# A decoder layer and a cross-attention layer: one exponential moved in ScalarE's order, one group of key copies moved in SP's order

## The chip, the cores and the metric

The kernel runs on one core of a Trainium2 chip. The metric is the device time of one execution in microseconds; several executions are timed and their median is given. One execution is recorded by the hardware profiler, and all rows below come from it. The engines are PE (TensorE, matrix products and transposes into PSUM), ScalarE (ACT, activations and copies), DVE (VectorE), POOL (GpSimd) and SP, which here only issues DMAs. Each works through its own instructions in order and waits on semaphores for the others.

## The reference

The input is x (32 sequences of 56 tokens, 128 wide) and a context (32 x 1500 x 128). Layer 0 is a decoder layer with 16 heads of 8:

```
h = layernorm(x);  q, k, v = split(h @ wqkv)
r = x + softmax(causal, padded(q k^T * 128**-0.5)) v @ wproj + b
kv = layernorm(ctx) @ ed_wkv;  q2 = layernorm(r) @ ed_wq
r = r + softmax(q2 k2^T * 128**-0.5) v2 @ ed_wproj + b
r = r + relu(layernorm(x) @ w1 + b1) @ w2 + b2
```

Layer 1 is a second cross-attention of r over the same context, without a layernorm of the context, with its own projections and biases, and a layernorm of the sum at the end:

```
out = layernorm(r + softmax((r Wq + bq)(ctx Wk + bk)^T / sqrt(8)) (ctx Wv + bv) @ Wo + bo)
```

## The kernel before

The program runs in stages, one behind the other with a barrier between: setup; projections and feed-forward; self-attention; cross-attention of layer 0; what follows it; cross-attention of layer 1; what follows it. The order of the work within a stage is written out by hand, one function per engine and step, and counts on semaphores tie the engines together.

**Self-attention** works on 16 pairs of sequences. In step p the engines are at different pairs. PE (`tensor_step`) transposes the probabilities of pair p in four groups (`turn_probabilities`, L710), projects the output of pair p - 1 (`project_out`, L719), transposes the normalised rows of pair p - 2 (`transpose_xhat`, L726), scores pair p + 2 (`score`, L693 and L698), projects the queries of pair p - 2 (L743) and multiplies the probabilities of pair p with the values (`weigh_values`, L735). The four groups of transposes use two PSUM banks in turn: the third may start when ScalarE has read the first (`p_read`). ScalarE (`scalar_step`) reads the weighed values of pair p - 1 (L669), stages queries (L647), reads the four groups of pair p (`read_probabilities`, L663), makes the exponential of pair p + 1 (`exponential`, L657), applies the gain of pair p - 2 (L676), reads its queries and stages values (L652). DVE (`vector_step`) normalises pair p - 2 (`xhat`, L602), sums the exponentials of pair p + 1 (`denominators`, L607 and L610), adds the residual of pair p - 1 and shifts the scores of pair p + 2 by their maximum (`shift`, L622 and L626). POOL divides the probabilities of pair p + 1 by their sums (`divide`, L577), builds the blocked keys of pair p + 3 (L569, two instructions) and makes the reciprocal deviation of pair p - 1 (L589), which the next step's `xhat` needs. Pairs 0 to 14 are each followed by another pair, so in steps 0 to 14 both the reads and the exponential occur.

**The cross loops** run over 32 items (one sequence each). For an item the context is transposed (L1067), keys are projected (`project_keys`, L1081) and split by ScalarE and DVE into a high part `k_hi` (`high_keys`, L1036) and a rest `k_lo` (`low_keys`, L978). A first pass of scores finds row maxima (`score_for_max`, L1100, read by DVE at L987). For the second pass SP copies `k_hi`, `k_lo` and `k_hi` again from on-chip memory into the operand `k_op` (`copy_keys`, L908, twelve DMAs of 32 partitions x 6000 B), and the queries' parts into `q_parts` (`copy_queries`, L918, twelve small DMAs). Scores (`score`, L1124), exponential (L1020) and weighted sums (L1140) follow in twelve tiles. PE's step b works on the scores of item b, the maxima of item b + 1 and the first keys of item b + 2. `k_hi` and `k_lo` exist once, so `high_keys(q, 0)` and `low_keys(q, 0)` wait until all copies of item q - 1 have landed. The context is loaded by `load` (L153, one DMA of 125 partitions x 6144 B) into one of two buffers.

In layer 0 DVE makes layernorm statistics of the context; its program ahead of the loop ends with the statistics of item 2 (`row_statistics(2, 0)`, L161, waiting for that load) and then `low_keys(1, 0)` and `low_keys(1, 1)`. In layer 1 the raw context is transposed and there are no statistics.

SP's queue ahead of the loop is, before the change: (layer 1: loads 0 and 1), queries 0, queries 1, load 2, keys 0, (layer 1: load 3). In layer 0 load 2 waits for `normed`, in layer 1 loads 2 and 3 wait for the transposes of items 0 and 1. In the loop (`sync_step`) SP does for step b: load b + 3 (layer 0), keys b + 1, queries b + 2, and in layer 1 load b + 4. The wait of keys 0 is on `k_lo` of item 0, and its lines are

```
sp.wait_ge(m["k_hi_done"], 3 * (q + 1))
sp.wait_ge(m["k_lo_done"], 3 * (q + 1))
```

Of the kernel before, what the change touches and what calls it, by code (L numbers as in the profile page):

```python
# [532 lines left out]
def self_attention(nc, s, own, ps, inputs, c0):  # L533
# [110 lines left out]
    def stage_queries(act, j, u):  # L644

        act.wait_ge(*m.done("scored", j - 2))
        nc.scalar.activation(q_pair[u][:, :, 0:T], qT[:, bass.ds(j * PT, PT)].rearrange("p (w t) -> p w t", t=T),  # L647
                             ACT.Copy).then_inc(m["q_staged"], 1)

    def stage_values(act, j, u):  # L650
        act.wait_ge(*m.done("weighed", j - 2))
        nc.scalar.activation(v_pair[u][:, :, :], v_all[:, bass.ds(2 * j, 2), :], ACT.Copy  # L652
                             ).then_inc(m["v_staged"], 1)

    def exponential(act, j, u):
        act.wait_ge(*m.done("shifted", j))
        nc.scalar.activation(probs[u][:, :, :], scores[u][:, :, :], ACT.Exp).then_inc(m["exped"], 1)  # L657

    def read_probabilities(act, j, u):
        act.wait_ge(*m.done("weighed", j - 2))  # L660
        for k in range(TJ):
            act.wait_ge(*m.part("p_turned", j, k + 1))
            nc.scalar.activation(probsT[u][:, TH * k:TH * k + TH, :].rearrange("p h n -> p (h n)"),  # L663
                                 ps[0:T, k % 2, :], ACT.Copy).then_inc(m["p_read"], 1)

    def read_weighed(act, j, u):
        act.wait_ge(*m.done("weighed", j))
        act.wait_ge(*m.done("projected", j - 2))
        nc.scalar.activation(wT[u][:, :, :, :].rearrange("p k w t -> p w k t"),  # L669
                             ps[:, 6, :].rearrange("p (w k t) -> p w k t", w=2, k=GH)[:, :, :, 0:T],  # L670
                             ACT.Copy).then_inc(m["weighed_read"], 1)

    def gain(act, j, u):
        act.wait_ge(*m.done("transposed", j))
        act.wait_ge(*m.done("q_projected", j - 2))
        nc.scalar.activation(h2T[u][:, :], ps[:, 3, 0:PT], ACT.Identity, bias=s["cols"][:, LN2_B:LN2_B + 1],  # L676
                             scale=s["cols"][:, LN2_G:LN2_G + 1]).then_inc(m["h2_done"], 1)

    def high_queries(act, j, u):
        act.wait_ge(*m.done("q_projected", j))  # L680
        act.wait_ge(*m.done("q_lo_done", j - 2))
        nc.scalar.activation(q32[u][:, :], ps[:, 2, 0:PT], ACT.Copy, scale=SCALE[0]).then_inc(m["q32_done"], 1)
        act.wait_ge(*m.done("q32_done", j))
        nc.scalar.activation(s["q_hi"][:, bass.ds(j * PT, PT)], q32[u][:, :], ACT.Copy).then_inc(m["q_hi_done"], 1)
# [92 lines left out]
    def scalar_step(act, p, u, has):  # L777
        if has(-1):
            read_weighed(act, p - 1, 1 - u)
        if has(3):  # L780
            stage_queries(act, p + 3, 1 - u)
        if has(0):
            read_probabilities(act, p, u)
        if has(1):
            exponential(act, p + 1, 1 - u)
        if has(-2):
            gain(act, p - 2, u)
            high_queries(act, p - 2, u)
        if has(2):
            stage_values(act, p + 2, u)  # L790
# [23 lines left out]
    with nc.Block() as block:  # L814
        @block.vector
        def _(dve):
            run_steps(dve, vector_step, -3, (2, NP - 4), NP + 2, NP)

        @block.gpsimd
        def _(pool):  # L820
            run_steps(pool, gpsimd_step, -3, (2, NP - 4), NP + 2, NP)

        @block.scalar
        def _(act):
            run_steps(act, scalar_step, -3, (2, NP - 4), NP + 2, NP)

        @block.tensor
        def _(pe):
            run_steps(pe, tensor_step, -3, (2, NP - 4), NP + 2, NP)
# [3 lines left out]
def cross_attention(nc, s, own, ps, ctx, layer, c0):  # L833
# [51 lines left out]
    def slot(b, k):  # L885

        return PROLOGUE_SLOTS + ITEM_SLOTS * b + k

    def tile_slot(b, n, kind):

        if kind == "full":
            return slot(b, TILE_SLOT[n]), TILE_SLOT[n] % 2
        if kind == "no context":
            return slot(b, NO_CTX_SLOT[n]), NO_CTX_SLOT[n] % 2
        return slot(b, n) - 2, n % 2


    def load(sp, q, u):
        load_context(nc, sp, ctx, raw[u], q, m[f"loaded{u}"])

    def copy_keys(sp, q, u, first):
        sp.wait_ge(m["k_hi_done"], 3 * (q + 1))
        sp.wait_ge(m["k_lo_done"], 3 * (q + 1))
        if not first:
            sp.wait_ge(m["slot_read"], slot(q - 2, TILE_SLOT[NT - 1]) + 1)
        for part, src in enumerate((k_hi, k_lo, k_hi)):
            for g in range(G):
                sp.dma_start(k_op[u][32 * part:32 * part + 32, g, :].bitcast(F32),  # L908
                             src[32 * g:32 * g + 32, :].bitcast(F32)).then_inc(m["copied"], 16)

    def copy_queries(sp, q, u, first):

        if not first:
            sp.wait_ge(m["q_op_done"], G * (q - 1))
        for part, src in enumerate((s["q_hi"], s["q_hi"], s["q_lo"])):
            for g in range(G):
                rows = src[32 * g:32 * g + 32, bass.ds(q * T, T)]
                sp.dma_start(q_parts[u][32 * part:32 * part + 32, g, :],  # L918
                             rows if part == 2 else rows.bitcast(F32)).then_inc(m[f"q_copied{u}"], 16)
# [95 lines left out]
    def exponential(act, b, u, n, kind, first):  # L1015
        act.wait_ge(m["scored"], NT * b + n + 1)
        if n >= NB or not first:
            act.wait_ge(m["summed"], NT * b + n + 1 - NB)
        k = tile_slot(b, n, kind)[1]
        nc.scalar.activation(probs[(NT * u + n) % NB][:, :].rearrange("p (a n) -> p a n", a=2),  # L1020
                             ps[0:JP, 2 * k:2 * k + 2, 0:2 * GT], ACT.Exp).then_inc(m["slot_read"], 1)
# [248 lines left out]
    def sync_step(sp, b, u, first, kind, more):  # L1270
        if layer == 0 and more:
            sp.wait_ge(m["normed"], b + 2)
            load(sp, b + 3, 1 - u)
        if kind != "last":
            copy_keys(sp, b + 1, 1 - u, first)
        if kind == "full":
            copy_queries(sp, b + 2, u, False)

    def load_after_transposes(sp, q, u):

        sp.wait_ge(m["transposed"], 2 * (q - 1))
        load(sp, q, u)
# [4 lines left out]
    def kind_of(b):  # L1287

        return "last" if b == B - 1 else "no context" if b == B - 2 else "full"

    with nc.Block() as block:
        @block.sync
        def _(sp):
            if layer == 1:
                load(sp, 0, 0)
                load(sp, 1, 1)
            copy_queries(sp, 0, 0, True)
            copy_queries(sp, 1, 1, True)
            if layer == 0:
                sp.wait_ge(m["normed"], 1)  # L1300
                load(sp, 2, 0)
            else:
                load_after_transposes(sp, 2, 0)
            copy_keys(sp, 0, 0, True)
            if layer == 1:
                load_after_transposes(sp, 3, 1)
            for b in range(0, LOOPED.start):
                sync_step(sp, b, b % 2, b == 0, "full", True)
                if layer == 1:
                    load_after_transposes(sp, b + 4, b % 2)  # L1310
            with sp.Fori(LOOPED.start, LOOPED.stop, 2) as b:
                for u in range(2):
                    sync_step(sp, b + u, u, False, "full", True)
                    if layer == 1:
                        load_after_transposes(sp, b + u + 4, u)
            for b in range(LOOPED.stop, B):
                sync_step(sp, b, b % 2, False, kind_of(b), b + 3 < B)
                if layer == 1 and b + 4 < B:
                    load_after_transposes(sp, b + 4, b % 2)
# [410 lines left out]
```

## Time and profile before

| | us |
|---|---|
| median of 3 runs | 1858.46 |
| lowest and highest | 1855.91, 1859.75 |
| the profiled execution, time | 1854.12 |
| the profiled execution, span | 1852.4 |
| PE, DVE, ACT, POOL busy | 1687.1, 1320.8, 1149.7, 628.7 |

All times in rows are microseconds from the start of the span. The granted clock of PE is given as a share of full speed: 1.00 is 2.4 GHz and 0.50 is 1.2 GHz. The self-attention lies at about 78 to 230 us, the cross loop of layer 0 begins at about 232 and that of layer 1 at about 1043 us.

### The profile page before, as it was taken

What the parts mean: (1) busy time and instruction counts of PE and PEld (TensorE: products, weight loads), DVE (VectorE), ACT (ScalarE), POOL (GpSimd) and SP (SyncE); (2) the same over time, 40 slices, a digit from 0 to 9 for tenths busy, and PEclk for the clock granted to TensorE, in tenths of its full rate; (3) what the DMA queues carried; (4) which work ended last, traced back from release to release, by engine and by line L of the source; (5) the groups of instructions that cost most, each with busy time, mean ns of one, the idle gap of its engine ahead of it and who ended that gap; (6) DMA issues with size and microseconds to landing.
All of it is one profiled execution on the core that took longest, in us unless ns stands there. A gap on an engine that the chain in (4) does not pass through costs nothing. (4 is left out here: it accounts for less than half of the span.)

```text
span 1852.4 us, 57224 instructions
## 1 busy us (share of the span) xinstructions
PE 1687.1 (91%) x20868; PEld 1354.9 (73%) x20868; DVE 1320.8 (71%) x3011; ACT 1149.7 (62%) x1501; POOL 628.7 (34%) x577
## 2 busy tenths in 40 slices
PE   4688759999999999999997579999999999999994
PEld 4544438888888888888886458888888888888874
DVE  3566458888888888888873357777777777777755
ACT  2255546666666666666665546666666666666662
POOL 1377534454555555555530211111111111111103
PEclk9899879999999999999998789999999999999998
DMA  3000045665555565656650256666666666666630
GB/s 91 1 0 0 1 85 134 137 142 138 140 140 139 141 140 139 140 139 141 139 111 18 57 124 141 140 140 139 139 139 139 139 138 139 140 139 142 133 65 21
DMA packets 92241, 206.97 MB, mean 112 GB/s; under 512 B 53532, under 2 KB 59452, under 8 KB 92156
## 3 DMA queue, kind: packets, MB, share of 16 engines
q1 hardware_dynamic: 90188, 204.85, 49.7%
q10 hardware_dynamic: 1968, 0.96, 0.3%
q8 instruction: 56, 0.92, 0.2%
q14 instruction: 29, 0.24, 0.0%
HBM read 51.83 MB, written 0.92 MB: 28 GB/s over the span
## 5 line engine op out<-in xcount | busy, mean ns | idle before, releaser
L987 DVE TENSOR_REDUCE c_part_max<-ps 128x1 f32<-128x500 f32 x1344 | 828.7, 671 | 240.2 <-PE ps L1100 231.0
L1020 ACT ACTIVATE c_probs<-ps 125x896 f32<-125x896 f32 x768 | 700.8, 917 | 219.6 <-PE ps L1124 137.8
L1124 PEld LDWEIGHTS ps<-c_q_op,c_k_op 103*125 103x125 f32 x3072 | 431.4, 190 | 164.2 <-issue 79.1
L1124 PE MATMUL ps<-c_q_op,c_k_op 103*125 103x224 f32 x3072 | 483.6, 287 | 37.1 <-issue 28.1
L1100 PE MATMUL ps<-c_k_hi,c_q_blk 128*128 128x500 f32 x1344 | 503.1, 444 | 3.6 <-DVE c_k_lo L978 1.4
L936 POOL TENSOR_TENSOR c_q_op<-c_q_parts,quad_mask 96x224 fp32r<-96x224 f32 x256 | 135.3, 558 | 869.0 <-DMA c_q_parts<-oT_all 625.4
L1140 PE MATMUL ps<-c_probs,c_v_op 125*32 125x168 f32 (+1 forms) x12288 | 323.9, 262 | 0.0
L1140 PEld LDWEIGHTS ps<-c_probs,c_v_op 125*32 125x32 f32 x12288 | 284.3, 110 | 43.1 <-ACT c_probs L1020 14.8
L1100 PEld LDWEIGHTS ps<-c_k_hi,c_q_blk 128*128 128x128 f32 x1344 | 226.2, 190 | 77.2 <-DVE c_part_max L987 53.1
L1081 PE MATMUL ps<-c_ctxT,wk 128*128 128x500 f32 x384 | 198.8, 603 | 0.5 <-ACT c_ctxT L1027 0.5
L1112 PE MATMUL ps<-wv,c_ctxT 128*125 128x128 f32 x1536 | 194.0, 276 | 0.0
L1112 PEld LDWEIGHTS ps<-wv,c_ctxT 128*125 128x125 f32 x1536 | 183.3, 188 | 10.5
L1050 ACT ACTIVATE c_v_op<-ps 125x1024 f32<-125x1024 f32 (+1 forms) x128 | 104.3, 817 | 101.2 <-PE ps L1112 101.2
L1027 ACT ACTIVATE c_ctxT<-ps 128x1000 f32<-128x1000 f32 x64 | 64.4, 1006 | 155.5 <-PE ps L1067 155.5
L978 DVE SCALAR_TENSOR_TENSOR c_k_lo<-ps,cols,c_k_hi 128x500 fp32r<-128x500 f32 x96 | 70.9, 739 | 60.6 <-ACT c_k_hi L1036 59.1
L926 POOL TENSOR_TENSOR c_q_blk<-q_hi,head_mask 128x896 fp32r<-128x896 f32 x64 | 108.1, 1689 | 8.0 <-PE ps L1100 8.0
L180 POOL TENSOR_TENSOR c_rstd<-c_ve,minus_half 125x12 f32<-125x12 f32 x32 | 72.6, 2270 | 88.4 <-DVE c_ve L173 88.3
L958 POOL TENSOR_TENSOR c_xhat<-c_raw,c_mv 125x1536 f32<-125x1536 f32 x31 | 85.7, 2765 | 4.3
L962 POOL TENSOR_TENSOR c_xhat<-c_xhat,c_rstd 125x1536 f32<-125x1536 f32 x31 | 85.5, 2757 | 2.4
L161 DVE BATCH_NORM_STATS2 c_stats<-c_raw 125x6 f32<-125x128 f32 x384 | 82.3, 278 | 3.1 <-DMA c_raw<-in_ctx_dram 3.1
L1002 DVE TENSOR_TENSOR c_q_op<-ps,ident 7x896 fp32r<-7x896 f32 x64 | 69.3, 1083 | 21.0 <-PE ps L1106 17.6
L978 DVE SCALAR_TENSOR_TENSOR c_k_lo<-ps,kv_bias,c_k_hi 128x500 fp32r<-128x500 f32 x96 | 67.6, 730 | 17.8 <-ACT c_k_hi L1036 16.5
(141 smaller groups left out, 1367.4 us busy)
## 6 DMA issues: line engine op xcount, KB each, us to landing
c_k_op<-c_k_hi SPq DMA_DIRECT2D x512, 187.5 KB, 5.4
c_raw<-in_ctx_dram SPq DMA_DIRECT2D x64, 750.0 KB
c_k_op<-c_k_lo SPq DMA_DIRECT2D x256, 187.5 KB, 5.3
c_q_parts<-q_hi SPq DMA_DIRECT2D x512, 7.0 KB, 4.0
c_q_parts<-oT_all SPq DMA_DIRECT2D x256, 7.0 KB, 2.7
x_all<-in_x_dram SPq DMA_DIRECT2D x1, 896.0 KB, 4.8
out_dram<-p_yb SPq DMA_DIRECT2D x8, 112.0 KB, 1.8
w<-in_L_xattn_ff_w_dram ACTq DMA_DIRECT2D x1, 256.0 KB, 7.1
```

Source lines behind the costliest of these rows:

```text
L926: nc.gpsimd.tensor_tensor(q_blk[u][:, :, :], qT.unsqueeze(1).to_broadcast([C, H, T]), s["head_mask"][:, :].unsqueeze(2).to_broadcast([C, H ...
L936: nc.gpsimd.tensor_tensor(q_op[u][0:96, g, :, :], parts.unsqueeze(1).to_broadcast([96, GH, T]), s["quad_mask"][0:96, :].unsqueeze(2).to_br ...
L958: nc.gpsimd.tensor_tensor(xhat[u][:, :, :], raw[u][:, :, :], mv[u][:, :, 0:1].to_broadcast([JP, NT, C]), ALU.subtract).then_inc(m["centred ...
L978: nc.vector.scalar_tensor_tensor(out=k_lo[:, JB * a:JB * a + JB], in0=ps[:, 4 + a, 0:JB], scalar=k_bias, in1=k_hi[:, JB * a:JB * a + JB].b ...
L987: nc.vector.tensor_reduce(part_max[:, i // 3, i % 3:i % 3 + 1], ps[:, 4 + i % 3, 0:JB], AX.X, ALU.max).then_inc(m["max_done"], 1)
L1020: nc.scalar.activation(probs[(NT * u + n) % NB][:, :].rearrange("p (a n) -> p a n", a=2), ps[0:JP, 2 * k:2 * k + 2, 0:2 * GT], ACT.Exp).th ...
L1050: nc.scalar.activation(v_op[u][:, 8 * part:8 * part + tiles, 0:H * VH].rearrange("p n (h e) -> p n h e", e=VH)[:, :, :, 0:D], ps[0:JP, 2 * ...
L1081: nc.tensor.matmul(ps[:, 4 + a, 0:JB], wk[:, :], ctxT[:, JB * a:JB * a + JB], start=True, stop=True).then_inc(m["k_projected"], 1)
L1100: nc.tensor.matmul(ps[:, 4 + a, 0:JB], rows, k_hi[:, JB * a:JB * a + JB], start=True, stop=True).then_inc(m["max_scored"], 1)
L1112: mm = nc.tensor.matmul(ps[0:JP, 2 * k + n // 4 - 2 * part, C * (n % 4):C * (n % 4) + C], ctxT[:, JP * n:JP * n + JP], wv[:, :], start=Tru ...
L1124: mm = nc.tensor.matmul(ps[0:JP, 2 * k + g // 2, GT * (g % 2):GT * (g % 2) + GT], k_op[u][:, g, JP * n:JP * n + JP], q_op[u][:, g, :, :].r ...
L1140: mm = nc.tensor.matmul(ps[32 * g:32 * g + 32, 7, c0:c1], v_op[u][:, n, GH * VH * g + v0:GH * VH * g + v0 + 32], probs[(NT * u + n) % NB][ ...
```

## The change

In the self-attention ScalarE makes the exponential of pair p + 1 ahead of the four reads of pair p, instead of behind them. In SP's program ahead of both cross loops the key copies of item 0 stand directly behind the queries of item 0, ahead of the queries of item 1 and the load of item 2 (in layer 1 ahead of the load of item 3 as before). Nothing is added or removed.

```diff
@@ -779,10 +779,10 @@
             read_weighed(act, p - 1, 1 - u)
         if has(3):
             stage_queries(act, p + 3, 1 - u)
+        if has(1):
+            exponential(act, p + 1, 1 - u)
         if has(0):
             read_probabilities(act, p, u)
-        if has(1):
-            exponential(act, p + 1, 1 - u)
         if has(-2):
             gain(act, p - 2, u)
             high_queries(act, p - 2, u)
@@ -1295,13 +1295,13 @@
                 load(sp, 0, 0)
                 load(sp, 1, 1)
             copy_queries(sp, 0, 0, True)
+            copy_keys(sp, 0, 0, True)
             copy_queries(sp, 1, 1, True)
             if layer == 0:
                 sp.wait_ge(m["normed"], 1)
                 load(sp, 2, 0)
             else:
                 load_after_transposes(sp, 2, 0)
-            copy_keys(sp, 0, 0, True)
             if layer == 1:
                 load_after_transposes(sp, 3, 1)
             for b in range(0, LOOPED.start):
```

## Rows read from the trace of the kernel before

**Rows 1.** Page, part 1: busy us, share of span, instructions.

```profile
PE 1687.1 (91%) x20868; PEld 1354.9 (73%) x20868; DVE 1320.8 (71%) x3011; ACT 1149.7 (62%) x1501; POOL 628.7 (34%) x577
```

**Rows 2.** Waits, 90 to 225 us: total us, times, longest.

```profile
PE ps L710 <- ACT a_probsT L663: 10.7, 15, 0.9
...
PE ps L726 <- DVE a_xhat L602: 5.2, 9, 1.2
...
PE ps L710 <- POOL a_probs L577: 3.6, 3, 1.5
```

**Rows 3.** Timeline of PE, self-attention: start us, us, instruction, idle before.

```profile
169.76 1.08 PE L710 MATMUL ps<-ident,a_probs 128*56 128x128 f32 x8 [0.83 <-ACT a_probsT L663]
...
174.86 1.07 PE L735 MATMUL ps<-a_probsT,a_v_pair 56*32 56x256 f32 x16
...
177.82 1.08 PE L710 MATMUL ps<-ident,a_probs 128*56 128x128 f32 x8 [0.91 <-ACT a_probsT L663]
```

**Rows 4.** Timeline of ScalarE (ACT), the same step.

```profile
169.03 1.06 ACT L663 ACTIVATE a_probsT<-ps 56x512 f32<-56x512 f32 x2
...
171.37 0.94 ACT L657 ACTIVATE a_probs<-a_scores 128x896 f32<-128x896 f32 x1
```

**Rows 5.** Timeline of PE, layer 0, first score.

```profile
273.98 1.15 PE L1124 MATMUL ps<-c_q_op,c_k_op 103*125 103x224 f32 x4 [10.95 <-issue]
```

**Rows 6.** Timeline of PE, layer 1, first score.

```profile
1085.36 1.15 PE L1124 MATMUL ps<-c_q_op,c_k_op 103*125 103x224 f32 x4 [9.49 <-issue]
```

**Rows 7.** Timelines of DVE: the shift, first step and a later one.

```profile
96.19 1.09 DVE L626 TENSOR_TENSOR a_scores<-ps,a_negmax 128x896 f32<-128x896 f32 x1
...
167.71 1.09 DVE L626 TENSOR_TENSOR a_scores<-ps,a_negmax 128x896 f32<-128x896 f32 x1
```

**Rows 8.** Timeline of PE, third transposes of the first step.

```profile
96.83 1.08 PE L710 MATMUL ps<-ident,a_probs 128*56 128x128 f32 x8 [0.40 <-ACT a_probsT L663]
```

**Rows 9.** Windows, self-attention: busy us by engine, PEclk, DMA share, GB/s.

```profile
101.40:102.70 1.30, 0.00 (x0) 0.03 (x1) 1.26 (x2) 1.03 (x3) 1.30 (x2) 1.00 0.00 0
211.90:215.30 3.40, 1.79 (x22) 0.80 (x20) 2.12 (x6) 2.25 (x5) 1.10 (x1) 1.00 0.00 0
215.40:222.10 6.70, 5.63 (x25) 4.22 (x25) 0.98 (x3) 2.76 (x5) 2.01 (x5) 0.50 0.00 0
```

**Rows 10.** Timeline of SP (DMA issues), layer 0.

```profile
247.50 0.47 SPq L153 DMA_DIRECT2D c_raw<-in_ctx_dram  x1
248.09 2.43 SPq L908 DMA_DIRECT2D c_k_op<-c_k_hi  x4
...
256.40 0.47 SPq L153 DMA_DIRECT2D c_raw<-in_ctx_dram  x1
```

**Rows 11.** Windows at the cross loops, DMA share and GB/s last.

```profile
249.00:262.00 13.00, 10.78 (x40) 5.61 (x38) 11.42 (x20) 4.53 (x5) 6.83 (x7) 0.91 1.01 177
264.00:273.00 9.00, 0.00 (x0) 0.00 (x0) 2.39 (x12) 0.00 (x0) 0.00 (x0) 0.64 0.32 78
...
1045.00:1056.00 11.00, 4.49 (x16) 3.27 (x17) 0.00 (x0) 5.02 (x4) 1.51 (x1) 0.54 0.36 139
```

**Rows 12.** Timeline of DVE, layer 0.

```profile
243.56 2.41 DVE L978 SCALAR_TENSOR_TENSOR c_k_lo<-ps,kv_bias,c_k_hi 128x500 fp32r<-128x500 f32 x3 [5.82 <-ACT c_k_hi L1036]
...
263.97 2.42 DVE L161 BATCH_NORM_STATS2 c_stats<-c_raw 125x6 f32<-125x128 f32 x12 [3.15 <-DMA c_raw<-in_ctx_dram]
274.76 1.38 DVE L978 SCALAR_TENSOR_TENSOR c_k_lo<-ps,kv_bias,c_k_hi 128x500 fp32r<-128x500 f32 x2 [8.37 <-ACT c_k_hi L1036]
```

**Rows 13.** Page, part 6: KB each, median us from issue to landing.

```profile
c_q_parts<-oT_all SPq DMA_DIRECT2D x256, 7.0 KB, 2.7
```

**Rows 14.** Timeline of SP, layer 1: key copies of two items.

```profile
1059.52 2.55 SPq L908 DMA_DIRECT2D c_k_op<-c_k_hi  x4
...
1089.77 2.46 SPq L908 DMA_DIRECT2D c_k_op<-c_k_hi  x4
```

**Rows 15.** Timeline of ScalarE, layer 1: high keys of item 2.

```profile
1106.20 0.68 ACT L1036 ACTIVATE c_k_hi<-ps,cols 128x500 fp32r<-128x500 f32 x1
```

## The prediction

> **What bounds the kernel now.** I read the page first, then the waits and timelines of the three stretches the diff touches, then the granted clock and DMA share by windows. TensorE (PE) is busy for 91% of the span [rows 1], but a share says nothing about one stage.
>
> In the self-attention the waits say what holds PE [rows 2]: it waits 15 times, 10.7 us in all, for ScalarE's probability reads (L663), 5.2 us for `xhat` and 3.6 us for POOL's divided probabilities. The timeline shows the first of these inside a step [rows 3]: the third group of transposes starts at 169.76 after 0.83 us of idling, because bank 0 must be read first. ScalarE reads it at 169.03 [rows 4], and the exponential that the change moves starts only at 171.37, behind all four reads. Step to step PE advances 8.06 us (169.76 to 177.82). PE's own order sets this loop, and ScalarE's first read of a pair ends a wait in every step.
>
> At both ways into the cross loops PE stands still: 10.95 us until 273.98 in layer 0 [rows 5] and 9.49 us until 1085.36 in layer 1 [rows 6]. The operation behind each wait is the first score, which needs item 0's key copies.
>
> **The exponential.** It is not removed; its 0.94 us [rows 4] go ahead of the first read. Consecutive ScalarE operations overlap a little, so I take 0.87 us. In the step shown its input is ready in time: DVE's shift ends at 167.71 + 1.09 = 168.80 [rows 7], ScalarE is free at 169.03 [rows 4]. So in each of the steps 0 to 14 the read, and PE's next transposes, come 0.87 us later; nothing covers that, since PE already waits there: 15 x 0.87 = 13.1 us. In step 0 the shift ends only at 97.28 [rows 7], so the exponential runs to 98.2 and the transposes of 96.83 [rows 8] start near 98.95: 2.1 us late, 1.2 more than the rule. Cost 14.3 us.
>
> What it gives back: the pair's sum, reciprocal and division start some 3 us earlier in the step. That removes PE's wait for divided probabilities (3.6). POOL's work after the division (the blocked keys, the reciprocal deviation) comes earlier too, and with it `xhat`; PE needs it no sooner, so that wait goes as well (5.2). Both at most in full: 8.8 us [rows 2]. Net 14.3 - 8.8 = +5.5.
>
> One thing more: just before the end of the stage PE was busy for 1.79 of 3.4 us and its granted clock then fell to 0.50, 1.2 GHz, for 6.7 us with 5.63 us of work [rows 9]. A wait for POOL that now goes stood there. At 2.4 GHz that work would be up to 2.8 us shorter; ScalarE's reads lie between, so I take 1.6. Stage: +3.9, bounds +2.7 and +5.5 (nothing else in the rows covers the 0.87; if it were wholly hidden, -8.8).
>
> **Layer 0.** SP's queue is in order. Before: second queries, load of item 2 (247.50), key copies (248.09 to 256.40), next load [rows 10]. The load has 125 partitions of 6 KB, 768 KB; the twelve key copies 32 partitions each, 2.30 MB. Loads alone run at 139 GB/s with a DMA share of 0.36; with the copies 177 GB/s at 1.01; at the end the copies alone crawl at 78 GB/s with 0.32 [rows 11]. So a load uses about 5 of the 16 DMA engines (0.32 to 0.36 of them), and copies behind it finish late on those five.
>
> After: the copies wait for `k_lo`, done at 243.56 + 2.41 = 245.97 [rows 12], and issue until 254.3 (8.3 us as before [rows 10]). At 177 GB/s 2.30 MB take 13 us and so are down by about 261, when PE is still projecting item 1's keys (free at 273.98 - 10.95 = 263.03 [rows 5]). The wait of 10.95 us at the score is gone. The second queries are wanted by `expand_queries(1)` at the head of POOL's step 0 and by `read_sums(1)`; behind it on POOL stand the query blocks of item 2 and the normalising of item 2, which needs its statistics anyway, and their products are read a step later, so that delay costs nothing.
>
> But what is late next? The twelve query copies (8.3 us, as the twelve key copies) come behind, and the load of item 2 is issued at 262.6 instead of 247.50. DVE's program has item 2's statistics ahead of `low_keys(1, 0)`, and they wait for that load [rows 12]. Alone the load takes 768 KB / 139 GB/s = 5.5 us plus 2.7 us, the page's time to landing for the smallest copies [rows 13]: 270.8 us. Statistics 2.42, so `k_lo` of item 1 starts at 273.2 against 274.76 [rows 12], and PE's maximum scores, which need it, stall until then. Gain 1.5 us, not 10.95. Bounds: with landing at once (5.5) 4.2; with the 16.5 us that the load took before (247.50 to 263.97), a loss of 6.8; there it shared the engines with 2.3 MB of copies, here with nothing, so the near end.
>
> **Layer 1.** Raw context goes straight to PE, and no statistics wait. Copies issue from about 1059 [rows 14], land near 1059 + 13 + 2.7 = 1075, and PE, free at 1085.36 - 9.49 = 1075.9 [rows 6], starts at once: 9.5 us earlier. But the loads of items 2 and 3 now follow at 1059 + 8.3 + 8.3 = 1075.6, and item 1's copies 4.4 us after the step's start (1089.77 - 1085.36 [rows 6, 14]), at 1080.3. They fall on the loads. Data flow from about 1077; by 1081.4 0.62 of 1.54 MB are in. Then eleven engines' copies (1.58 MB at 177 less the load's 55 GB/s [rows 11]; 55 is 768 KB in the 14 us or so of before) take 13.0 us, in which 0.71 MB of load pass; the rest takes 1.4 us and the five engines' copies (0.72 MB at 78 GB/s) 9.2 us: done at 1105.0, landed near 1106. ScalarE needs them for `high_keys(2, 0)`, which ran at 1106.20 [rows 15], with the step's last exponential behind it in its queue and the next scores behind that. Gain 0.2 us; bounds 9.5 (no hold-up) and -2 (the estimate 2.2 us short).
>
> **Sum.** 3.9 - 1.5 - 0.2 = +2.2 us. The profiled execution has a span of 1852.4 us and a time of 1854.12, some 1.7 us around the span; the median 1858.46 is 4.3 us above that, and the steps hold in either. Predicted 1858.46 + 2.2 = 1860.7. Faster or slower here means beyond 0.2%, 3.7 us, about what a measurement of this kernel can tell from no change.
>
> **Rivals.**
> (A) The forecast: chance 0.47, own range 1856 to 1865.
>
> (B) The clock falls inside the self-attention loop. PE's wait before the third group grows from 0.83 to 1.7 us in every step. An idle 1.30 us was taken at a granted 1.00 (101.40 to 102.70), but after the stretch with 1.79 us busy of 3.4 the clock fell [rows 9]; a step of after has a stretch much like it around the wait. A fall costs up to half of the work done under it: 5.63 us for the one shown, so 2.8; where it ends sooner 1.5. Two falls decide (+5.2 or more); four give 2.2 + 4 x 1.7 = +9, 1867; one in each second step +14, 1872. For it: the row of the fall. Against it: the row of 101.40, which kept 1.00. The Trainium skill ("TensorE: Matmul & The Clock Gate", A second HAM failure mode: psum-queue depth-cycling) speaks against the change: short idling between groups of matmuls, often repeated, makes the clock go back and forth; by that rule the sum would be the +14 us. The trace bears it out so far only at the stage's end. Chance 0.38 for B, the slow side.
>
> (C) The key copies bring what PE waited: statistics and loads don't bind. Then 3.9 - 10.95 - 9.49 = -16.5, 1842; with layer 1 alone 3.9 - 1.5 - 9.5 = -7.1, 1851. It needs the second items' copies to be down 7 us sooner than the 78 GB/s row lets them. Chance 0.10.
>
> (D) The moved exponential costs PE nothing, and only the waits of 8.8 us go: -8.8 - 1.7 = -10.5, 1848. It contradicts the 15 waits for L663. Chance 0.05.
>
> **Numbers.** A gives same 0.37, slower 0.09, faster 0.01; B slower 0.33, same 0.05; C faster 0.08, same 0.02; D faster 0.05. Faster 0.14, same 0.44, slower 0.42. The range 1853 to 1869 leaves out most of C and D (0.10) and B's far end (0.08).
>
> **What the profile after would show.** PE's wait for L663 near 1.7 us a step, 24 to 26 us in all; no wait for POOL's probabilities, next to none for `xhat`; steps of about 8.65 us; a granted clock of 1.00 through the loop (A) or 0.50 in pieces (B). In layer 0 PE no longer waiting at L1124 but at L1100 for `k_lo`, DVE idling at L161 for the load until about 271. In layer 1 the first score near ten us sooner, and ScalarE waiting some 8 us for the copies at L1036 one item later. Wrong would be the prediction if that last wait is short (faster) or the clock falls (slower).

## The result and the profile after

The changed kernel takes 1868.83 us (median of 5 runs, 1864.41 to 1876.87), the kernel before 1857.38 in the same session: ratio 1.0065, 95% interval 1.0035 to 1.0095, so it is slower by more than the noise. The forecast was 1860.7 and no measurable change; the time lies at the upper end of its range, beside rival B's 1867. The profiled execution has a span of 1863.7 us and a time of 1865.38, 11.3 us of span more than before.

To see where they arose I divided each span at the same instructions: the first score of the self-attention (SA), its last query projection (L743), the third L1106 of a cross loop (the maxima of item 2) and the first context transposes of layer 1. "Entry" is the way to the third L1106, in layer 0 from that last query projection and in layer 1 from those first transposes; "rest of loop 1" runs from there to the last L1106. "At clock 0.50" is the part of the stage in which the profile records a granted clock of 0.50.

| us | SA | of it at clock 0.50 | entry, layer 0 | rest of layer 0 and between | entry, layer 1 | rest of loop 1 |
|---|---|---|---|---|---|---|
| before | 147.47 | 17.9 | 91.01 | 731.34 | 77.95 | 662.15 |
| after | 153.51 | 30.6 | 89.32 | 731.79 | 82.91 | 663.64 |
| difference | +6.0 | +12.7 | -1.7 | +0.5 | +5.0 | +1.5 |

The remaining columns lie between 727 and 733 and between 662 and 664 in all kernels of this study but one. The rest of loop 1 is 663.45 us also with the exponential alone, where SP's order is that of before, so its +1.5 is not put down to the key copies. What is to be explained is +6.0 (forecast +3.9), -1.7 (forecast -1.5) and +5.0 (forecast -0.2).

**Self-attention.** The waits of PE from 90 to 235 us, against [rows 2]:

```profile
PE ps L710 <- ACT a_probsT L663: 26.3, 16, 2.1
...
PE ps L726 <- DVE a_xhat L602: 1.3, 1, 1.3
```

POOL's probabilities are no longer waited for, `xhat` once, and the wait for the first read has grown from 10.7 to 26.3 us (25.9 up to 225 us, where the window of [rows 2] ends). The timeline of ScalarE shows why, as [rows 4] did: the exponential now stands ahead of the read.

```profile
185.02 0.94 ACT L657 ACTIVATE a_probs<-a_scores 128x896 f32<-128x896 f32 x1
185.86 1.06 ACT L663 ACTIVATE a_probsT<-ps 56x512 f32<-56x512 f32 x2
```

The timeline of PE, first two steps around a fall of the clock, then one at full clock:

```profile
158.71 1.88 PE L710 MATMUL ps<-ident,a_probs 128*56 128x128 f32 x8 [1.67 <-ACT a_probsT L663]
160.39 1.83 PE L719 MATMUL ps<-wproj_heads,a_wT 128*112 128x128 f32 x8
...
168.52 1.60 PE L710 MATMUL ps<-ident,a_probs 128*56 128x128 f32 x8 [1.75 <-ACT a_probsT L663]
...
186.58 1.08 PE L710 MATMUL ps<-ident,a_probs 128*56 128x128 f32 x8 [1.75 <-ACT a_probsT L663]
...
188.37 0.26 PE L726 MATMUL ps<-ident,a_xhat 112*128 112x112 f32 x1
188.40 0.65 PE L693 MATMUL ps<-a_bias,a_ident_r 128*128 128x448 f32 x2
...
194.76 1.08 PE L710 MATMUL ps<-ident,a_probs 128*56 128x128 f32 x8 [1.67 <-ACT a_probsT L663]
```

Two things are to be seen. The step from 186.58 to 194.76 takes 8.18 us, hardly more than the 8.06 of [rows 3], though its wait is 0.8 us longer. That step is no exception: between 120 and 210 us the steps of the kernel before take 7.73 to 8.65 us, 8.14 in the mean, and those of the changed kernel at full clock, from 116 to 203 us, 8.18 to 8.26. And the step that starts at 158.71 takes 9.81, since the eight transposes last 1.88 us instead of 1.08. Four steps of the loop are that long (9.6 to 9.9 us), and a fifth fall, at 100.6, lies in the first step (8.64 us). The windows ahead of and behind two falls:

```profile
120.00:123.90 3.90, 2.53 (x28) 1.49 (x26) 3.09 (x5) 2.75 (x7) 3.27 (x5) 1.00 0.00 0
124.50:127.90 3.40, 3.40 (x17) 3.14 (x16) 0.64 (x3) 1.33 (x4) 2.84 (x2) 0.50 0.02 5
154.60:158.50 3.90, 2.44 (x28) 1.47 (x26) 3.18 (x5) 2.84 (x8) 3.18 (x5) 1.00 0.00 0
158.70:162.00 3.30, 3.29 (x16) 3.00 (x17) 0.76 (x2) 1.53 (x3) 2.43 (x2) 0.50 0.00 0
```

PE was busy for 2.5 of 3.9 us at 1.00, and the work after the long wait then ran at 0.50, 1.2 GHz. The kernel before has no such fall between 96 and 215 us; its fall at 215.3 [rows 9], at the end of the stage, is gone.

**Layer 0.** Timelines of SP, DVE and PE, in this order, against [rows 5, 10, 12]; the stage starts 6.7 us later here (last query projection at 235.54 instead of 228.89):

```profile
253.48 2.43 SPq L908 DMA_DIRECT2D c_k_op<-c_k_hi  x4
...
269.81 1.12 SPq L153 DMA_DIRECT2D c_raw<-in_ctx_dram  x2
```

```profile
278.58 2.42 DVE L161 BATCH_NORM_STATS2 c_stats<-c_raw 125x6 f32<-125x128 f32 x12 [10.32 <-DMA c_raw<-in_ctx_dram]
280.91 2.01 DVE L978 SCALAR_TENSOR_TENSOR c_k_lo<-ps,kv_bias,c_k_hi 128x500 fp32r<-128x500 f32 x3
```

```profile
268.83 1.78 PE L1124 MATMUL ps<-c_q_op,c_k_op 103*125 103x224 f32 x4
...
281.69 0.78 PE L1100 MATMUL ps<-c_k_hi,c_q_blk 128*128 128x500 f32 x1 [9.85 <-DVE c_k_lo L978]
```

The wait at the score is gone and stands one instruction group later, at L1100, behind DVE's statistics of a load that is issued 22 us later than before. Without the shift the load is issued at 263.1 (forecast 262.6) and `k_lo` starts at 274.2 (forecast 273.2, before 274.76).

**Layer 1.** Timelines of PE, ScalarE and SP, against [rows 6, 14, 15]; the stage starts 5.4 us later here:

```profile
1080.76 0.80 PE L1124 MATMUL ps<-c_q_op,c_k_op 103*125 103x224 f32 x4
...
1116.05 1.15 PE L1124 MATMUL ps<-c_q_op,c_k_op 103*125 103x224 f32 x4 [14.17 <-ACT c_probs L1020]
```

```profile
1114.43 0.68 ACT L1036 ACTIVATE c_k_hi<-ps,cols 128x500 fp32r<-128x500 f32 x1 [14.25 <-DMA c_k_op<-c_k_hi]
```

```profile
1081.74 0.86 SPq L153 DMA_DIRECT2D c_raw<-in_ctx_dram  x2
1084.06 2.42 SPq L908 DMA_DIRECT2D c_k_op<-c_k_hi  x4
```

The first score comes 10.0 us sooner in the stage. Then ScalarE waits 14.25 us for item 1's key copies, PE behind it. The two loads went out 2.3 us ahead of these copies. The windows of that stretch, and the first 7.4 us of PE behind the wait:

```profile
1082.90:1097.70 14.80, 14.22 (x178) 12.19 (x177) 11.30 (x19) 9.28 (x12) 3.76 (x5) 1.00 0.91 171
1097.70:1102.60 4.90, 4.18 (x24) 2.69 (x22) 3.55 (x6) 2.36 (x3) 0.00 (x0) 1.00 0.42 129
1102.60:1113.00 10.40, 0.00 (x0) 0.00 (x0) 0.00 (x0) 0.00 (x0) 0.00 (x0) 0.57 0.33 79
...
1116.05:1123.44 7.39, 7.39 (x112) 5.71 (x112) 2.06 (x3) 4.33 (x6) 3.75 (x5) 0.65 0.43 120
```

The trace's records of single rows say who moves in each: the 250 rows of both loads (6144 B each) run from 1082.9 to 1102.8; of the 384 rows of the copies (6000 B each) 264 run until 1097.7, none until 1102.6, and the last 120 from 1102.6 to 1113.0 at 79 GB/s and a DMA share of 0.33. 120 is 5/16 of 384: as if five engines took their part of the copies only when the loads were done. The Trainium skill ("DMA: Bandwidth & Descriptors", Why a DMA increments its semaphore by 16 and not by 1) says that a DMA uses the largest number of engines up to 16 that divides its slowest dimensions; 125 partitions give 5, and the share of 0.33 and the 120 rows agree, and so does the share of 0.31 of the two loads of layer 0 in this kernel, while no key copies move:

```profile
276.00:278.50 2.50, 0.00 (x0) 0.00 (x0) 0.00 (x0) 0.00 (x0) 0.00 (x0) 0.50 0.31 130
```

### The profile page after: what moved, and what is told of

It is laid out like the page before. It is cut to its first block and busy times, and to the rows that moved or that the text cites. A ratio compares the mean times of both kernels' runs of the same rounds, so it can differ in the third digit from the quotient of the medians.

```text
span 1863.7 us, 57224 instructions
## 1 busy us (share of the span) xinstructions
PE 1687.2 (91%) x20868; PEld 1358.4 (73%) x20868; DVE 1315.7 (71%) x3011; ACT 1149.2 (62%) x1501; POOL 628.3 (34%) x577
## 5 line engine op out<-in xcount | busy, mean ns | idle before, releaser
L1100 PE MATMUL ps<-c_k_hi,c_q_blk 128*128 128x500 f32 x1344 | 503.2, 444 | 13.7 <-DVE c_k_lo L978 11.5
L1140 PEld LDWEIGHTS ps<-c_probs,c_v_op 125*32 125x32 f32 x12288 | 284.5, 111 | 43.1 <-ACT c_probs L1020 14.7
L1100 PEld LDWEIGHTS ps<-c_k_hi,c_q_blk 128*128 128x128 f32 x1344 | 226.2, 190 | 87.9 <-DVE c_part_max L987 53.5
L1112 PEld LDWEIGHTS ps<-wv,c_ctxT 128*125 128x125 f32 x1536 | 183.0, 188 | 10.3
L161 DVE BATCH_NORM_STATS2 c_stats<-c_raw 125x6 f32<-125x128 f32 x384 | 82.3, 277 | 10.3 <-DMA c_raw<-in_ctx_dram 10.3
L1036 ACT ACTIVATE c_k_hi<-ps,cols 128x500 fp32r<-128x500 f32 x96 | 65.5, 682 | 27.3 <-DMA c_k_op<-c_k_hi 17.8
```

Of the source, the lines that this page charges most:

```text
L1100: nc.tensor.matmul(ps[:, 4 + a, 0:JB], rows, k_hi[:, JB * a:JB * a + JB], start=True, stop=True).then_inc(m["max_scored"], 1)
L1112: mm = nc.tensor.matmul(ps[0:JP, 2 * k + n // 4 - 2 * part, C * (n % 4):C * (n % 4) + C], ctxT[:, JP * n:JP * n + JP], wv[:, :], start=Tru ...
L1140: mm = nc.tensor.matmul(ps[32 * g:32 * g + 32, 7, c0:c1], v_op[u][:, n, GH * VH * g + v0:GH * VH * g + v0 + 32], probs[(NT * u + n) % NB][ ...
```

## The experiments

My theory after the result had two parts. In the self-attention the longer wait lets the clock fall; the wait itself costs next to nothing. In layer 1 item 1's copies stand behind two loads on a few engines. Rivals: the wait itself costs the time; the copies are slow wherever the loads stand.

| kernel | SA | at 0.50 | entry 0 | entry 1 | median us | ratio to before, 95% |
|---|---|---|---|---|---|---|
| exponential alone | 153.30 | 30.4 | 92.00 | 77.81 | 1861.54 | 1.0018 (1.0001 to 1.0036) |
| keys alone | 148.60 | 25.7 | 89.65 | 83.34 | 1860.34 | 1.0014 (0.9995 to 1.0033) |
| load 3 after keys 0 | 146.82 | 20.5 | 78.31 | 74.36 | 1840.73 | 0.9921 (0.9889 to 0.9952) |
| load 3 after keys 1 | 148.82 | 25.9 | 79.96 | 70.43 | 1846.61 | 0.9938 (0.9914 to 0.9963) |
| exponential between reads | 136.97 | 11.6 | 80.09 | 75.26 | 1830.36 | 0.9859 (0.9836 to 0.9882) |
| exponential first, filler | 146.12 | 13.0 | 89.35 | 83.38 | 1859.26 | 1.0020 (1.0005 to 1.0035) |
| statistics behind | 153.40 | 30.5 | 87.29 | 83.16 | 1865.77 | 1.0054 (1.0036 to 1.0073) |
| load 3 in queries 1 | 148.71 | 22.4 | 77.67 | 73.50 | 1840.02 | 0.9917 (0.9893 to 0.9940) |
| after, cut loads | 153.43 | 30.5 | 86.15 | 67.61 | 1844.03 | 0.9939 (0.9917 to 0.9962) |
| before, cut loads | 147.47 | 17.9 | 81.23 | 73.29 | 1838.46 | 0.9901 (0.9883 to 0.9920) |
| between, after's order, cut | 137.04 | 11.8 | 87.54 | 71.96 | 1833.16 | 0.9866 (0.9843 to 0.9888) |
| between, load 3 after keys 0, cut | 137.33 | 17.9 | 78.18 | 66.26 | 1817.59 | 0.9793 (0.9772 to 0.9814) |

**The exponential alone.** SP's order as before; `scalar_step` as in the change.

> The moved exponential alone; SP's order as in the kernel before. Theory (the clock): all that the self-attention lost comes from this edit, and it comes from the granted clock falling to 0.50 inside the loop, some five times at about 1.5 us each. Then the last project_queries of the self-attention stands 5.5 to 6.5 us later than in the kernel before, steps at full clock take 8.2 us, five or so take 9.7, both ways into the cross loops are as before, and the time is 5 to 7 us above it. Rival (the wait alone): every step is longer by the 0.87 us of the exponential, 8.6 to 8.7 us, at a clock of 1.00 throughout, and the stage is 3.9 us longer. Second rival (the loss lies in the cross loops): within 1 us of the kernel before.

The self-attention takes 153.30 us with five falls and four long steps, the entries stay within 1 us of before: the theory's picture. The median is only 3.7 us above before, less than the 5 to 7 expected from one profile. Over 12 executions the mean clock lies between 0.962 and 0.968 and the time between 1870 and 1856, the lowest time at the highest clock; the kernel before varies as much (0.962 to 0.969, 1867 to 1854). That the number of falls differs between executions is a guess, since only one was profiled.

**The keys alone.** The self-attention as before, SP's order as in the change.

> The moved key copies alone, in both layers; the self-attention as in the kernel before. Theory: layer 0 gives back 1.5 us (the stop moves from the score to DVE's statistics of item 2, which wait for the later load), layer 1 loses some 5 us (item 1's copies meet the loads of items 2 and 3 and ScalarE waits 14 us for them), sum +3.5 to +4.5 us. Rival (that what layer 1 lost was brought by the different phase of the longer self-attention): layer 1 near the forecast of -0.2 us, sum -2 to 0 us.

Layer 0 gives back 1.4 us and layer 1 loses 5.4, as in the changed kernel: the loss in layer 1 does not come from the longer self-attention. The median is 2.5 us above before (3.5 to 4.5 expected), and the interval includes no change. The two edits by themselves add up to 0.32% where both together measured 0.65%; the intervals are wide enough for them to add up.

**Load 3 after keys 0.** Here and in the next run the exponential stands as before.

```diff
             copy_queries(sp, 0, 0, True)
-            copy_queries(sp, 1, 1, True)
 ... load 2, then:
             copy_keys(sp, 0, 0, True)
-            if layer == 1:
+            if layer == 0:
+                sp.wait_ge(m["normed"], 2)
+                load(sp, 3, 1)
+            else:
                 load_after_transposes(sp, 3, 1)
+            copy_queries(sp, 1, 1, True)
```

(and `sync_step` of step 0 leaves out load 3 in layer 0)

> Without the moved exponential. In both layers SP's order is queries of item 0, load of item 2, key copies of item 0, load of item 3, queries of item 1. Theory (collision of loads and copies, and lateness of the load): the load of item 2 is down before the copies start, so in layer 0 statistics of item 2 wait for nothing and the first maximum scores of item 1 run near 267 us where the kernel before has 275.86; in layer 1 item 1's copies meet no load, are down some 15 us after their first issue, and ScalarE's 14 us wait is gone. Some 9 us gained in each layer, at most 2 to 3 us of it lost again to the load of item 3 on the tail of item 0's copies: 14 to 18 us faster than the kernel before. Rival (item 1's copies take 25 us or more wherever the loads stand): in layer 1 the long wait stays, and only layer 0 gains, 5 to 9 us.

14.7 us faster by the ratio; entry 0 is 12.7 us shorter, where the first maxima of item 1 run at 265.19. Layer 1 gains only 3.6: the 14 us wait is gone, but the first score still waits, here and in the run with load 3 in queries 1 (the timelines of PE, one kernel each):

```profile
1068.87 1.15 PE L1124 MATMUL ps<-c_q_op,c_k_op 103*125 103x224 f32 x4 [4.41 <-issue]
```

```profile
1069.00 1.15 PE L1124 MATMUL ps<-c_q_op,c_k_op 103*125 103x224 f32 x4 [5.02 <-issue]
```

**Load 3 after keys 1.**

```diff
         if kind != "last":
             copy_keys(sp, b + 1, 1 - u, first)
+        if layer == 1 and first:
+            load_after_transposes(sp, 3, 1)
```

(ahead of the loop: queries 0, load 2, keys 0, queries 1)

> Without the moved exponential. Queries of item 0, load of item 2, key copies of item 0, queries of item 1; the load of item 3 stays ahead of item 1's key copies in layer 0 and stands behind them in layer 1. Theory: layer 1 as in the run with load 3 behind item 0's copies or 1 to 2 us better, since no load meets the tail of item 0's copies; in layer 0 the first stop goes too, but item 1's copies follow the load of item 3 by some 4 us and meet it, land about 26 us after their first issue (as item 0's did in the kernel before), and the second item's first score waits some 5 to 8 us for them: 10 to 14 us faster than the kernel before. Rival (no collision: copies are slow by themselves): both runs alike.

Entry 1 is the best of the uncut kernels, 70.43: item 1's rows run in one piece of 10.5 us, 1074.5 to 1085.0. But the rest of loop 1 takes 670.39, 8.2 us more than before, and PE's waits for the exponentials in it rise from 0.4 to 7.1 us. The stop that I expected in layer 0 was 2.4 us, not 5 to 8. In the entry the collision is shown; that the rest of the loop pays because load 3 and the later loads now meet the copies of the next items is argued and not shown.

**Load 3 in queries 1.** As load 3 after keys 0, but load 3 stands behind the first four of the twelve query copies of item 1.

```diff
+            copy_queries(sp, 1, 1, True, (0, 1))
             ...load 3...
-            copy_queries(sp, 1, 1, True)
+            copy_queries(sp, 1, 1, True, (1, 3))
```

> As the run with load 3 behind item 0's key copies, but load 3 stands behind the first four of the twelve query copies of item 1, some 2.5 us later. Theory: the 4.4 us that TensorE still waits in layer 1 for item 0's copies come from that load meeting their tail; 2.5 us later most of the tail is down, and the wait falls to 1 to 3 us, while item 1's copies, issued 8 us later still, meet nothing new: 1 to 3 us less than that run. Rival (the tail of item 0's copies is late for another reason): the 4.4 us stay.

The wait stays, 5.02 us: my reason was wrong. Load 3 went out some 2 us later, and in both runs its rows move only from 1065.3 on, behind the copies' rows. What is still under way with the copies is load 2: its last rows run until 1056.2, 7 to 8 us into the copies, which then take 18 to 19 us instead of 10.5. The last run of this section, with cut loads, bears this out.

**Exponential between the reads**, on the order of load 3 after keys 0.

```diff
         for k in range(TJ):
+            if k == 2 and ahead is not None:
+                exponential(act, j + 1, ahead)
             act.wait_ge(*m.part("p_turned", j, k + 1))
```

> SP's order as in the run with load 3 behind item 0's key copies; in the self-attention the exponential of the next pair stands between the second and the third read, not ahead of the first. Theory: the wait of TensorE that the changed kernel lengthened is the one for the first read, so it stays at 0.83 us here and the granted clock stays 1.00 through the loop, while the division still starts some 2 us earlier, so the waits for POOL's probabilities and for xhat go, each xhat wait with the 0.4 us by which the operation behind it also came late. From the first score to the last query projection 137 to 142 us, against 147.5 in the kernel before and 153.5 in the changed one. Rival: the third and fourth reads, now 0.6 us later, hold up the weighing, and the stage stays at 146 to 148. Second rival: the earlier division does not matter, the clock falls in any shorter step; 148 to 153.

The first rows are ScalarE's timeline, the others PE's:

```profile
148.78 1.06 ACT L665 ACTIVATE a_probsT<-ps 56x512 f32<-56x512 f32 x2
149.74 0.94 ACT L657 ACTIVATE a_probs<-a_scores 128x896 f32<-128x896 f32 x1
150.58 1.06 ACT L665 ACTIVATE a_probsT<-ps 56x512 f32<-56x512 f32 x2
```

```profile
149.51 1.08 PE L712 MATMUL ps<-ident,a_probs 128*56 128x128 f32 x8 [0.83 <-ACT a_probsT L665]
...
157.27 1.08 PE L712 MATMUL ps<-ident,a_probs 128*56 128x128 f32 x8 [0.91 <-ACT a_probsT L665]
```

The step is 7.76 us and the stage 136.97, 10.5 less than before and 9.9 less than with the same order of SP: the early division is worth that when the first read doesn't pay for it. From 90 to 235 us PE waits 2.6 us for POOL's probabilities and `xhat` where the kernel before waits 10.1, and the fall of the clock at 215.3 is gone too. The later third and fourth reads hold up nothing.

**Exponential first, with a filler.** The changed kernel with extra work for PE, which adds no result.

```diff
         for k in range(TJ):
+            if k == 2:
+                pe.wait_ge(*m.done("r1_done", j - 2))
+                for _ in range(10):
+                    nc.tensor.transpose(ps[:, 7, 128:256], s["ident"][:, :], s["ident"][:, :])
```

> The changed kernel, with ten transposes of the identity into an unused part of a bank ahead of TensorE's wait for the first read in every step: the wait is as long, but TensorE works through 1.3 us of it. They add work and no result. Theory (the clock): no granted clock of 0.50 inside the loop, all steps near 8.2 us, and the stage 145 to 147 us where the changed kernel has 153.5 and the kernel before 147.5. Rival (the longer wait itself costs): 152 to 154. If the ten transposes do not fit into the wait, steps of more than 8.3 us would show it.

PE's timeline, filler (L709) and transposes:

```profile
152.99 1.25 PE L709 MATMUL ps<-ident 128*128 128x128 f32 x10
154.83 1.08 PE L714 MATMUL ps<-ident,a_probs 128*56 128x128 f32 x8 [0.58 <-ACT a_probsT L663]
...
163.11 1.08 PE L714 MATMUL ps<-ident,a_probs 128*56 128x128 f32 x8 [0.66 <-ACT a_probsT L663]
```

The step is still 8.28 us and the read comes no sooner, but the loop keeps 1.00, and the stage takes 146.12, 7.4 us less than in the changed kernel. This parts the theory from its rival: the falls cost 7.4 us. All of it lies in the loop: from the third transposes of the first step to those of the last step the filler run takes 119.11 us and the changed kernel 126.49, before and behind them they differ by less than 0.1. All four profiles with the exponential first and no filler have five falls in that stretch, the filler run none. Over all executions, too, the filler run is nearer to the kernel before (1.0020) than the changed kernel is (1.0065). The filler run's stage is 1.4 us shorter than that of the kernel before, but that is no clear gain: five other kernels with the self-attention of before take 146.82 to 148.82, and three of them have a fall near 104 us.

**Statistics behind the low keys**, on the changed kernel.

```diff
-            if layer == 0:
-                row_statistics(dve, 2, 0, range(NT))
             low_keys(dve, 1, 0, False)
             low_keys(dve, 1, 1, False)
+            if layer == 0:
+                row_statistics(dve, 2, 0, range(NT))
```

> The changed kernel with DVE's statistics of item 2 behind the low keys of item 1 instead of ahead of them; nothing of SP's order differs. Theory (the load of item 2 binds layer 0 through DVE's order): TensorE's 9.85 us at the maximum scores of item 1 fall to under 1 us, and some 3 to 5 us come back as a wait for the normalised item 2 inside the first step; layer 0's entry (last query projection to the third item's maxima) 82 to 86 us, against 89.3 in the changed kernel and 91.0 before. Layer 1 as in the changed kernel. Rival (the copies of item 0 or the second queries bind): entry stays at 88 to 90.

DVE's timeline:

```profile
270.54 0.74 DVE L978 SCALAR_TENSOR_TENSOR c_k_lo<-ps,kv_bias,c_k_hi 128x500 fp32r<-128x500 f32 x1 [0.85 <-ACT c_k_hi L1036]
278.23 2.42 DVE L161 BATCH_NORM_STATS2 c_stats<-c_raw 125x6 f32<-125x128 f32 x12 [6.96 <-DMA c_raw<-in_ctx_dram]
280.56 0.73 DVE L978 SCALAR_TENSOR_TENSOR c_k_lo<-ps,kv_bias,c_k_hi 128x500 fp32r<-128x500 f32 x1
```

Neither expectation came: entry 0 is 2.0 us shorter, and PE still waits 7.01 us, two maxima later. The third `low_keys` of item 1 belongs to step 0 and now stands behind the statistics, as the first did before. That the late load binds through DVE's order holds; this move was one instruction short of showing its full price. The runs with load 2 ahead of the keys show it: entry 0 is 9 to 12 us shorter there than in the changed kernel.

**Cut loads**, on the changed kernel, on the kernel before, and on two orders with the exponential between the reads.

```diff
-    sp.dma_start(raw[:, :, :]..., ctx...[:, bass.ds(q, 1), :]).then_inc(loaded, 16)
+    for lo, hi in ((0, 112), (112, JP)):
+        sp.dma_start(raw[lo:hi, :, :]..., ctx...[lo:hi, bass.ds(q, 1), :]).then_inc(loaded, 16)
```

> The changed kernel with each context load cut into two, of 112 and of 13 of its 125 partitions, bytes and order the same. Alone, the load of 125 partitions showed a DMA share of 0.36, as if on five or six of the 16 engines. Theory (what layer 1 lost is that item 1's copies meet two loads that sit on a third of the engines): spread over 16 and 13 engines a load's 768 KB take some 2 to 4 us and hold no copy up for long; item 1's copies are down some 17 to 19 us after their first issue instead of 30, ScalarE's 14.3 us at the high keys shrink to 0 to 3 us, layer 1's entry from 82.9 to 68 to 72; in layer 0 the load lands 2 to 4 us sooner, so the entry falls from 89.3 to 85 to 87. In all 12 to 18 us faster than the changed kernel, 0 to 6 us faster than the kernel before; the self-attention stays at 153. Rival (the total of bytes in flight holds up the copies, not the engines that the loads sit on): 3.8 MB at some 177 GB/s take 22 us and more, the wait at the high keys stays over 6 us.

> The kernel before with the same cut of the loads, as the control. Theory: item 0's copies no longer trail on the engines of the load that is issued next to them, so the first scores come 4 to 9 us sooner in each layer (waits of 10.95 and 9.49 us before), 8 to 16 us faster than the kernel before in all. Rival (bytes): waits stay within 3 us of the old ones.

> The changed kernel's SP order, the exponential between the second and the third read, and the cut loads. By the theory the self-attention takes 137 us, layer 0's entry 85 to 87 (DVE still waits for the late load of item 2), layer 1's 68 to 72: a time near 1830. If the loads cannot be made harmless by the cut, above 1840.

> As the fastest so far (exponential between the reads; loads of items 2 and 3 directly ahead of and behind item 0's key copies), with the cut loads. By the theory TensorE's 4.8 us at layer 1's first score shrink to 0 to 2 us and layer 0 stays at 78 to 80: 3 to 6 us below that run, 1824 to 1828. If the cut does nothing where no load is late, 1830.

In the changed kernel with cut loads the windows of loads and copies, and ScalarE at item 2's high keys:

```profile
1074.50:1080.00 5.50, 4.92 (x38) 4.43 (x37) 3.90 (x7) 4.15 (x6) 3.77 (x5) 1.00 1.00 255
1080.00:1091.80 11.80, 11.80 (x156) 9.85 (x155) 9.81 (x16) 7.72 (x9) 0.00 (x0) 1.00 1.02 208
```

```profile
1093.27 0.68 ACT L1037 ACTIVATE c_k_hi<-ps,cols 128x500 fp32r<-128x500 f32 x1 [1.26 <-DMA c_k_op<-c_k_hi]
```

The same bytes in the same order: both loads run in 6.2 us (1074.5 to 1080.7) instead of 19.9, at a DMA share of 1.00 where an uncut load alone showed 0.31 (above) to 0.36 [rows 11], and the copies in one piece of 11.8 us. ScalarE's wait falls from 14.25 to 1.26 us and entry 1 from 82.91 to 67.61, better than the kernel before by 10.3. The rival, that the bytes in flight bind, falls. Layer 0 gains 3.2 us, no more, since DVE still waits for the load (to 275.16). The control gains too, 9.8 and 4.7 us in the entries: the kernel before paid for the same five engines. Its waits at the first scores are short, as expected (10.95 and 9.49 before):

```profile
265.56 0.67 PE L1125 MATMUL ps<-c_q_op,c_k_op 103*125 103x224 f32 x4 [2.50 <-issue]
...
1066.53 1.15 PE L1125 MATMUL ps<-c_q_op,c_k_op 103*125 103x224 f32 x4 [2.45 <-issue]
```

Both are faster than expected (the control by 18.4 us, 8 to 16 expected). Part of that lies in the stretch between the loops (727 to 729 instead of 731 us), at whose end PE waits for layer 1's first load: 8.07 us in the control instead of 10.36, and 7.34 in the changed kernel with cut loads instead of 10.63.

All together, with load 2 ahead of the keys and load 3 behind them, gives 1817.59 us, 2.1% under the kernel before, and 6 us better than I expected. PE's wait at layer 1's first score is gone, with the same order of SP as in the run of the exponential between the reads, so it was the loads that held up item 0's copies there; the timelines of that run and of this one:

```profile
1060.88 1.15 PE L1126 MATMUL ps<-c_q_op,c_k_op 103*125 103x224 f32 x4 [4.79 <-issue]
```

```profile
1050.84 0.80 PE L1127 MATMUL ps<-c_q_op,c_k_op 103*125 103x224 f32 x4
```

With the changed kernel's order the exponential and the cut loads give 1833.16.

## Why the prediction was wrong

**The bound and the places** were right: PE in the self-attention, item 0's key copies at both entries, and where each new wait would stand (L663, L1100 behind L161, L1036 one item later).

**The exponential: the step that failed is that the granted clock keeps 1.00 through the loop; rival B, that it falls there, was put at 0.38 behind the forecast at 0.47.** I wrote against it that a row kept 1.00 over an idle 1.30 us. The loop of after has the longer wait in every step, and its clock fell; the filler run prices the falls at 7.4 us. The Trainium skill ("TensorE: Matmul & The Clock Gate", A second HAM failure mode: psum-queue depth-cycling) tells of a bf16 kernel in which short idling between groups of matmuls, often repeated, made the clock go back and forth. The trace agrees in part: five falls in the loop of after, not one in every second step, none when PE has work in the wait, and none in the loop of before, which idles 0.3 to 0.9 us at the same place.

The rest of that sum was wrong the other way. The wait is as forecast: 26.3 us in all, forecast 24 to 26. So are its two ends: the late exponential of step 0 costs 2.1 us ahead of the loop (forecast 2.1), and behind the last third transposes 1.5 us come back (forecast 1.6), where the fall at 215.3 is gone. But steps at full clock take 8.18 to 8.26, not 8.65. From the third transposes to the score's first product it was 172.22 - 169.76 = 2.46 us in the step of [rows 3] and is 188.40 - 186.58 = 1.82: 0.64 us came back, of which the list of waits had named 0.21. The same stretch of the other steps between 120 and 210 us took 2.13 to 3.13 us, and takes 1.82 now at full clock. The operations around the late `xhat` stood further apart (the score's product 0.30 us behind the transposes of `xhat` in the step of [rows 3], 0.03 now); "both at most in full: 8.8 us" was therefore too small a bound, and "nothing covers that" was wrong for the 0.87 us of a step. Without the falls the edit would have been near nothing (-1.4 us in the filler run, where kernels with the old self-attention differ by 2.0), not +3.9. So the 2.1 us by which the sum missed the stage are two larger misses of opposite sign, +7.4 and some -5.3; that it came out so near was luck.

**Layer 0** came as forecast in mechanism, and in the sum of the entry: -1.7 for -1.5. `k_lo` itself started 1.0 us later than forecast, 0.5 us ahead of before instead of 1.5; the rest came behind it, since item 1's three `low_keys` now run in one piece of 2.01 us, where the third of them ran only at 277.58 before, 2.8 us behind the first.

**Layer 1: right in mechanism, and mis-sized by 5.2 us.** The first score is 10.0 us sooner (forecast 9.5). In the stage's time of before the loads ended at 1102.8 - 5.4 = 1097.4, forecast 1095.8; the rows of the five engines took 10.4 us, forecast 9.2; so `high_keys(2, 0)` ran at 1109.0 and not at 1106.2, 2.8 us beyond the old start. And one cost was not in the sum: behind the 14 us wait the clock was at 0.50 (0.65 in the mean of the 7.39 us), so the scores and products that took 4.98 us in the kernel before (1108.09 to 1113.07) took 7.39, 2.4 us more. The window of before, against the last one under Layer 1 above:

```profile
1108.09:1113.07 4.98, 4.98 (x112) 4.13 (x112) 2.58 (x4) 4.00 (x6) 3.67 (x5) 1.00 0.42 140
```

2.8 + 2.4 = 5.2, measured +5.0; the bound of -2 that I gave was too near.

So the forecast's +2.2 missed 2.1 us in the self-attention and 5.2 in layer 1. Together with +1.5 in the rest of loop 1, whose cause is open, and 0.3 elsewhere this is the span's 11.3. The median's difference, 11.5 us, is as large, but its executions spread over 12 us (1864.41 to 1876.87), so the terms are those of the profiled one.

Open stays why the falls come in these steps and not in others.

## What to carry to other kernels

A wait in a loop can have two prices: its length, and the clock after it; before a wait is lengthened, look for work to put into it, or put the moved operation where no other engine waits for what is behind it (here the place two reads further down turned +6.0 us into -10.5). When a queue's order is changed, write down for every transfer which engines it sits on and what stands behind it there: the number of partitions in a load, not its bytes, decided layer 1. And a new order has to be followed one item further than the stall it removes, since both entries only handed the wait on.

## What the runs showed of the hardware

A load of 125 partitions alone ran at a DMA share of 0.31 to 0.36, and of the copies issued behind two such loads 120 of 384 rows waited until the loads were done; cut into 112 and 13 partitions two loads took 6.2 us instead of 19.9. The same program was granted mean clocks from 0.962 to 0.968 in twelve executions and took between 1870 and 1856 us. Ten identity transposes per step, 1.25 us of work without a result, made the self-attention 7.4 us shorter, since the granted clock then stayed at 1.00 in its loop.
